# Two silu stretches in place of one in the second layer of a recurrent kernel, and its projection fills at other units

**Profiler page.** One profiled execution on the slowest core, in us unless ns is written; L12 is line 12 of the kernel. 1 busy time (PEld: TensorE's weight loads), 2 busy tenths in 40 slices (PEclk: granted clock), 3 DMA queues, 4 the chain that ended last, 5 costly groups with the idle time before them and its releaser, 6 DMA issues.

```text
span 2497.0 us, 33904 instructions
## 1 busy us (share of the span) xinstructions
PE 1993.4 (80%) x10936; PEld 1438.6 (58%) x10936; DVE 2243.1 (90%) x2395; ACT 1366.3 (55%) x2242; POOL 1567.8 (63%) x740
## 2 busy tenths in 40 slices
PE   6787868878887868777686986978879878798686
PEld 3455646555555646555564765756656566576575
DVE  3699999999999999999998889988898899888995
ACT  3555555546455555546466474574654745647452
POOL 0456666656666666667666666656666566576764
PEclk9897989989897989989698997988979979899787
DMA  1333434334443434334465665646655656566573
GB/s 42 117 132 126 140 116 147 128 119 146 134 136 127 140 115 149 129 121 160 154 216 170 194 219 161 212 163 188 216 168 179 208 175 198 167 203 200 183 236 113
DMA packets 189111, 396.16 MB, mean 159 GB/s; under 512 B 20801, under 2 KB 105089, under 8 KB 188929
## 3 DMA queue, kind: packets, MB, share of 16 engines
q1 hardware_dynamic: 182880, 384.63, 47.9%
q0 software_dynamic: 4096, 8.40, 1.1%
q10 hardware_dynamic: 1952, 0.87, 0.1%
HBM read 370.36 MB, written 23.46 MB: 158 GB/s over the span
## 4 chain that ended last, share of the span: by engine, by line
issue 34%; POOL 27%; PE 18%; DVE 17%; DMA 2%; ACT 1%; POOLq 1%; DVEq 0%; SPq 0%; ACTq 0%
POOL weighted L944 20%; DVE hs L937 6%; DVE b_ps L929 5%; PE y_ps L896 4%; PE side_ps L493 4%; POOL sorted_x L433 2%; POOL sp_t L960 2%; PE b_ps L878 2%; DMA block_x<-sorted_x 1%; POOL g_tok L438 1%; PE side_ps L546 1%; PE side_ps L380 1%; PE side_ps L390 1%; PE side_ps L525 1%; DVE stats L692 1%
## 5 line engine op out<-in xcount | busy, mean ns | idle before, releaser
L944 POOL TENSOR_TENSOR weighted<-hs,c_sb 128x1024 f32<-128x1024 f32 x512 | 1222.3, 2389 | 798.7 <-DVE hs L937 788.4
L937 DVE TENSOR_TENSOR_SCAN hs<-decay,b_ps 128x1024 f32<-128x1024 f32 x512 | 1168.6, 2282 | 23.6 <-POOL weighted L944 3.0
L929 DVE TENSOR_TENSOR b_ps<-u,b_ps 128x1024 f32<-128x1024 f32 x512 | 620.1, 1211 | 136.1 <-PE b_ps L878 125.7
L896 PE MATMUL y_ps<-ident,weighted 128*128 128x128 f32 x4096 | 623.9, 303 | 6.4 <-POOL weighted L944 5.7
L896 PEld LDWEIGHTS y_ps<-ident,weighted 128*128 128x128 f32 x4096 | 556.6, 158 | 96.8 <-issue 31.0
L912 ACT ACTIVATE decay<-dt,A 128x1024 f32<-128x1024 f32 x512 | 585.2, 1146 | 48.1 <-DVE hs L937 47.9
L878 PE MATMUL b_ps<-parts,spread 96*128 96x512 bf16 x1024 | 342.4, 419 | 185.7 <-DVE hs L937 185.4
L878 PEld LDWEIGHTS b_ps<-parts,spread 96*128 96x128 bf16 x1024 | 89.0, 104 | 338.0 <-DVE hs L937 228.8
L493 PE MATMUL side_ps<-xnT,conv_mm 128*128 128x512 f32 x512 | 244.2, 622 | 1.6 <-ACT xnT L584 0.8
L588 ACT ACTIVATE xl<-side_ps,conv_b 128x512 f32<-128x512 f32 x64 | 44.0, 688 | 212.4 <-PE side_ps L493 212.4
L493 PEld LDWEIGHTS side_ps<-xnT,conv_mm 128*128 128x128 f32 x512 | 97.3, 200 | 106.4 <-issue 101.1
(11 more groups left out here) (167 smaller groups left out, 2824.1 us busy)
## 6 DMA issues: line engine op xcount, KB each, us to landing
c_sb<-c_rows SPq DMA_DIRECT2D x512, 512.0 KB, 3.8
expert<-in_experts SPq DMA_DIRECT2D x120, 578.0 KB, 4.8
block_x<-sorted_x SPq DMA_DIRECT2D x120, 64.0 KB, 3.6
sorted_y<-block_y SPq DMA_DIRECT2D x120, 64.0 KB, 3.6
x_tok<-in_x SPq DMA_DIRECT2D x8, 512.0 KB, 4.5
x_back<-in_x SPq DMA_DIRECT2D x8, 512.0 KB, 5.9
x<-x_back SPq DMA_DIRECT2D x8, 512.0 KB, 3.4
x_tok<-x SPq DMA_DIRECT2D x8, 512.0 KB, 4.7
```

What stands on the lines that cost most here:

```text
L896: mm = pe.matmul(y_ps[:, cols], weighted[kr % 4][:, cols], ident[:, :], is_transpose=True, start=(layer == 1 and n == 0 and j % 4 == 0), s ...
L929: dve.tensor_tensor(b_ps[k % 2][:, :], u[:, c, :], b_ps[k % 2][:, :], ALU.mult).then_inc(inject_ready, 1)
L937: dve.tensor_tensor_scan(hs[k % 2][:, :], decay[k % 4][:, :], b_ps[k % 2][:, :], 0.0, ALU.mult, ALU.add)\
L944: pool.tensor_tensor(weighted[k % 4][:, :], hs[k % 2][:, :], c_sb[k % 4][:, :], ALU.mult)\
```

**Timings so far.**

| what | value |
|---|---|
| median of 3 runs (range) | 2491.98 us (2490.94 to 2493.33) |
| profiled execution, its span | 2498.79 us, 2497.0 us |
| VectorE busy | 2243.1 us (90%) |
| TensorE matmul busy | 1993.4 us (80%) |
| GpSimd busy | 1567.8 us (63%) |
| ScalarE busy | 1366.3 us (55%) |
| injections (L929), mean of one | 512, 1211 ns |
| scans (L937), mean of one | 512, 2282 ns |
| idle before the injections, most of it for B from TensorE (L878) | 136.1 us, 125.7 us |

**Computes.**

```python
xn = layernorm(x)
left = silu(causal_conv(xn @ W_left.T) + conv_b)          # "x": 256 channels
delta = clip(softplus(left @ W_delta.T + b_delta), 1e-4, 10)   # "dt"
B, C = left @ W_B.T, left @ W_C.T                         # "proj": 16 states each
h = exp(delta * A) * h + (delta * left) * B               # scan over the tokens
y = sum_n(h * C)
s = (layernorm(y * silu(xn @ W_right.T)) * ln_g + ln_b) @ W_out.T   # the inner silu: "z"
g = silu(expert_ffn(xn))                                  # top expert of 8; "the gate"
x = x + s * g
```

**Patch.** In the second layer the silu of x goes to unit 12; the silus of z and of the gate go to unit 19. The fills dt00 and dt01 go from units 20 and 21 to 16 and 19, proj0 from 22 to 20, proj1 from 23 to 22, dt10 from 24 to 23; the fills of z and of the output move by a unit at most. The steps behind them (the rest of B, the softplus of the first half, u) go one unit earlier, and the gate's product and the final addition two units later. In the first layer both silu stretches stay at unit 12, in one.

```diff
@@ FRONT[1], BACK[1]
-             (11, "x11", 1), (13, "z0", 1), (15, "z1", 1), (16, "z2", 1), (17, "z3", 1), (20, "dt00", 1), (21, "dt01", 1),
-             (22, "proj0", 1), (23, "proj1", 1), (24, "dt10", 1), (25, "dt11", 1)],
+             (11, "x11", 1), (12, "z0", 1), (14, "z1", 1), (16, "dt00", 1), (17, "z2", 1), (18, "z3", 1), (19, "dt01", 1),
+             (20, "proj0", 1), (22, "proj1", 1), (23, "dt10", 1), (25, "dt11", 1)],
-            [(3, "yT0", 1), (5, "yT2", 1), (8, "yT1", 1), (10, "yT3", 1), (12, "out0", 1), (14, "out1", 1)],
+            [(3, "yT0", 1), (5, "yT2", 1), (8, "yT1", 1), (10, "yT3", 1), (13, "out0", 1), (15, "out1", 1)],
-        AFTER_B = [{13, 15, 17, 19, 21, 23, 25}, {3, 8, 13, 15}]
-        BLOCKS_AFTER_B = {20, 21}
+        AFTER_B = [{13, 15, 17, 19, 21, 23, 25}, {3, 8, 14, 16}]
+        BLOCKS_AFTER_B = {14, 20, 21}
-        LAST_BACK = 23
+        LAST_BACK = 24
-        S_GATE, S_Z = (6, 2), (12, 18)
-        S_REST, S_SP, S_U = 24, (22, 26), 26
-        S_ADD = (9, 20)
+        S_GATE, S_SILU_X = (6, 2), (12, 12)
+        S_SILU_Z, S_MUL, S_ADD = (12, 19), 21, (9, 22)
+        S_REST, S_SP, S_U = (24, 23), ((22, 26), (21, 26)), (26, 25)
...
-        def act_silu(act, g, like):
-            if like + 1 < 2 * SEQS:
-                B, q, layer = (g, like), (like + 1) % 2, layer_at(like + 1)
-                for name in (("z2", "z3"), ("z3",))[layer]:
-                    taken(act, B, name)
+        def act_silu(act, g, like, k):
+            f = plan(like)
+            x, z = k == S_SILU_X[f] and like + 1 < 2 * SEQS, k == S_SILU_Z[f]
+            if not x and not z:
+                return
+            B, q, layer = (g, like), (like + 1) % 2, layer_at(like + 1)
+            if x:
+                taken(act, B, "x11")
                 for c in range(CH):
                     i = act.activation(xl[q][:, c, :], xl[q][:, c, :], ACT.Silu)
                 i.then_inc(silu_ready, 1)
+            if z and layer is not None:
+                for name in (("z2", "z3"), ("z3",))[layer]:
+                    taken(act, B, name)
                 for n in range(2):
                     act.activation(zs[q][:, 4 * n:4 * n + 4, :], zs[q][:, 4 * n:4 * n + 4, :], ACT.Silu)
-            if layer_at(like) == 0:
+            if z and layer_at(like) == 0:
...
-            if layer_at(like - 1) == 1:
+            if z and layer_at(like - 1) == 1:
...
             nc.scalar.preload_act_table_set(EXP_LN)
...
-            if layer == 1 and k == S_Z[1] + 1:
+            if layer == 1 and k == S_MUL:
...
-                    if k == S_Z[plan(like)]:
-                        act_silu(act, g, like)
+                    act_silu(act, g, like, k)
```

More of the change, by code:

```diff
@@ L598, in act_front @@
                                ACT.Exp, scale=-1.0).then_inc(done, 1)
-            if k == S_REST + 1:
+            if k == S_REST[layer] + 1:
                 act.wait_ge(rest_ready, g + 1)
@@ L615, in act_front @@
                 n = CH * g + c + 1
-                if k == S_SP[c] + 2:
+                if k == S_SP[layer][c] + 2:
                     act.wait_ge(shifted, n)
                     act.activation(sp_a[c], sp_t, ACT.Exp, scale=-GAMMA).then_inc(low_ready, 1)
-                if k == S_SP[c]:
+                if k == S_SP[layer][c]:
                     if c == 1:
@@ L804, in dve_front @@
                     .then_inc(experts_ready, 1)
-            if k == S_REST:
+            if k == S_REST[layer]:
                 r = RANK if layer == 0 else 0
@@ L810, in dve_front @@
                     .then_inc(rest_ready, 1)
-            if k == S_REST + 2:
+            if k == S_REST[layer] + 2:
                 dve.wait_ge(mid_ready, g + 1)
@@ L819, in dve_front @@
                     dve.scalar_tensor_tensor(sp_e[c], sp_e[c], -LN_ERROR, sp_a[c], ALU.add, ALU.max).then_inc(log_ready, 1)
-                if layer == 1 and k == S_SP[c] + 4:
+                if layer == 1 and k == S_SP[layer][c] + 4:
                     dve.wait_ge(dt_ready, CH * g + c + 1)
                     dve.tensor_scalar(dt[q][:, c, :], dt[q][:, c, :], 1e-4, 10.0, ALU.max, ALU.min).then_inc(clipped, 1)
-            if k == S_U:
+            if k == S_U[layer]:
                 if layer == 1:
@@ L957, in pool_front @@
             for c in range(CH):
-                if k == S_SP[c] + 1:
+                if k == S_SP[layer][c] + 1:
                     pool.wait_ge(low_ln, CH * g + c + 1)
                     pool.tensor_tensor(sp_t, sp_t, sp_a[c], ALU.add).then_inc(shifted, 1)
-                if k == S_SP[c] + 3:
+                if k == S_SP[layer][c] + 3:
                     pool.wait_ge(log_ready, CH * g + c + 1)
```

**Predicted.** Bound: VectorE's injection and scan, unit by unit, waiting on TensorE's spread of B. Of 8.48 us of waits 4 go, unit 12 costs 0.5: 3.5 us a stage, 28 over eight, 2492 - 28 = 2464 us, range 2435 to 2494.

**Effect.** Faster: a run takes 0.55% less time than it did.

The changed kernel takes 2480.8 us (median of 12 runs, 2472.28 to 2492.17) against 2496.19 us for the kernel before (median of 12, 2488.48 to 2503.92). The ratio is 0.9945, interval 0.9926 to 0.9964: about 14 us faster by the ratio, half of the 28 us forecast and inside the range of the times given.

The account below looks back on a forecast made before the run.

Parts of the forecast that it names:

- unit 12 and its neighbours cost 0.5 us a stage: Second layer, around unit 12: the early silu stretch, with decays three units ahead, was to cost 0.5 us a stage.
- the strongest way to a slower kernel: Rival: three costs, 2.3 + 3.8 + 3.1 against 6.2, give +3 us a stage and 2516 us; slower had chance 0.14.
- the fills at units 16 and 19: Rival's first cost: the moved fills dt00 and dt01 each cost a wait like the 1.15 us one, 2.3 together.
- a stretch at unit 12 that idles TensorE: Rival's second cost: ScalarE's early stretch of about 4.6 us idles TensorE as the 3.77 us wait did, 3.8 us.
- a late stretch that keeps half of the first two waits: Rival's third cost: ScalarE's stretch at unit 19 keeps half of the 3.53 and 2.71 us waits, 3.1 us.
- the first two waits: Second layer, latter half of a stage: VectorE's waits of 3.53 and 2.71 us, 6.24 together; 4 expected gone.
- Over eight stages: The gain of 3.5 us a stage was counted for eight stages, 28 us in all.
- the last two: Waits of 1.15 and 1.09 us, where block and fill stand together: partly gone, partly back at 16 and 19, net zero.
- holds TensorE for 3.77 us: ScalarE's stretch of about 7.6 us idles TensorE 3.77 us for an eviction; the dt fill behind takes 3.26 us.
- one more pair, 2.56 us a stage: Added table loads on ScalarE, 2.56 us a stage, taken as harmless because ScalarE isn't the end's bound.

**Why the prediction named the right side and twice the size.**

Here "from scan 12 to 19" is the time between the starts of those two of the 32 scans of a stage, summed over the seven second-layer stages with expert blocks in one trace of each kernel. The early stretch is ScalarE's silu of x at unit 12 with its two table loads, the late one the silus of z and of the gate at unit 19. Filler work is a spread of B made several times over itself.

**Main cause.** The gain is the split of the silus; the moved fills give a little over half of it back. With the kernel before and the split alone the time was 2461.7 us (ratio 0.9876, interval 0.9850 to 0.9903), 19 us under the full change (2480.8 us, ratio 0.9945, 0.9926 to 0.9964). With the full change but z0, z1, the two outputs and the expert block of unit 14 at their old places it was 2472.0 us (ratio 0.9905, 0.9874 to 0.9937). The moved fills without the split weren't run.

**The step that failed: "unit 12 and its neighbours cost 0.5 us a stage", with no price for the moved fills.** From scan 12 to 19 the change cost 16.2 us over the seven stages, 2.3 us each (226.3 against 210.1): the 1.8 us that the forecast left out are 12.6 us over seven stages, where the whole forecast missed by 14. z0's fill came to unit 12, and its eviction put the early silu stretch off by 1.2 us; the expert block's eviction behind the stretch came late, TensorE waited 1.85 to 1.95 us in every stage, and in five of seven its clock was then at the lower level, so that the block's product took 1.8 to 1.9 us and not 1.06 and the injection of unit 16 waited 3.7 to 4.3 us. The sum is smaller than that wait, since two of about 1.1 and 1.3 us before the injections of units 13 and 15 went, in place of which one scan a stage waits 1.0 to 1.4 us for GpSimd. Three runs show the parts: with filler work on TensorE over the wait and nothing else altered, the product ran at full clock and the injection waited 0.5 to 0.9 us in six stages; with the early stretch cut from 4.6 to 2.0 us the wait for ScalarE was gone; with z0, z1, the outputs and that block put back, the silus, dt and projection left where the change put them, the time from scan 12 to 19 was 210.0 us again. So the loss belongs to those five places and not to the split, nor to the moved dt and projection; that of the five it is z0's eviction is read from the timelines and wasn't run alone. As the strongest way to a slower kernel I had named three costs: the fills at units 16 and 19 (2.3 us), a stretch at unit 12 that idles TensorE (3.8), and a late stretch that keeps half of the first two waits (3.1). The second happened, at 1.9 us of idling and for a reason that I hadn't seen; the third came out near its size, 2.2 to 3.4 us in six stages, and the sum of the forecast had allowed for 2.24 of it; of the first there is little, 0.7 to 0.9 us behind the fill at 16 in two stages (0.9 to 1.0 us in four with z0 and its neighbours put back) and none over 0.35 us behind the one at 19.

**"Over eight stages."** It was seven. The stage ahead of the first block stage, which I counted with 3.5 us of gain, has one such wait of 0.51 us before the change, and it lost 3.7 us (143.2 to 146.9): proj0's eviction there stands behind the late stretch, TensorE waits 3.08 us and 2.63 us for the projection's bank, dt10's fill takes 3.48 us and not 1.89, and the injection behind it waits 3.83 us. With the split alone the stage takes 143.2 us.

**What the old waits give back.** The forecast took 4 of the 6.24 us of the first two waits of a stage's latter half as gone, and the last two, 2.24 us, as net zero. That is nearly the right sum. From scan 19 to 28, where those four waits stand, a stage gained 3.6 us (25.5 over seven). But the split alone gains the same there (26.5), so moving dt and proj added next to nothing to it (28.2 with both, and z0 and its neighbours at their old places). In most stages of the changed kernel the injections' waits there came to about 3 us against 8.2; it lost 1.2 us a stage in another place, as one subtraction of VectorE (the rest of B) took 2.6 us on average where it took 1.4.

**What the first of those waits was.** The forecast said that ScalarE's long stretch holds TensorE for 3.77 us, and took the fill of 3.26 us behind it as given. The kernel before with filler work over that gap, and ScalarE unchanged, brought the fill to 1.98 us and the wait of 3.53 us to 1.05: about 2.5 us of it were the clock. That goes with what the split alone did: it cut that gap of TensorE from 2.5 to 3.9 us to 0.4 to 2.0 us, and the injection's wait behind it was gone in six stages of seven.

**The table loads.** I counted one more pair, 2.56 us a stage, as free on ScalarE. With the late pair and its silus replaced by copies the time was 2481.7 us, level with the change. The Trainium skill, "ScalarE: Activation LUTs", section "Table sets: the hidden batching unit", advises to do all calls of one set together. Here the measurement differs: two stretches with twice the loads, each load 1.28 us, beat one stretch by about 31 us (ratio 0.9876). ScalarE had idle time for the loads (busy 55% of the span), and what counted was how long TensorE waited behind the longest stretch.

**What stays open.** The changes in the parts named add up to 6 us (-25.5 + 16.2 + 3.7 - 0.5 for the last stage), the ratio's interval says 9 to 18. The rest lies in the first twelve units of the stages, where all these kernels do the same: 407.6 us in the one trace of before, 395.6 in that of the change, 397.0 to 406.5 in the other six. The same units hold 9.5 of the 10 us between the split alone and the run with z0 and its neighbours put back. There the traces differ by how long TensorE's clock was at 1.2 GHz, 81 us before and 65 in the changed kernel, 63 to 82 in the other six. Whether that is chance or an effect of how the stage ahead ends isn't settled. Filler work at unit 14 and the shorter early stretch also brought only 2 to 3 us in the medians, less than the noise, where the traces show 8 and 10 between scans 12 and 19; in both, TensorE then met the DMA of the block's rows in one stage, which took 35.5 and 35.6 us from scan 12 to 19.

**What to carry to other kernels.**

When a long stretch on one engine is cut in two, look at what is queued right before each piece: an eviction that came ahead of one put it off by 1.2 us here, and the five moves around it cost 16.2 us where the cut had won 25.5. Change one thing at a time: here the half of the change that moved no fill was worth more than the whole. And price a wait of TensorE with the slower work that may follow it, not by its own length; filler matmuls in the gap tell the two apart.

**What the runs showed of the hardware.**

Behind a wait of TensorE of 1.85 to 1.95 us in the changed kernel its clock was at 1.2 GHz in five stages of seven, and in two, with the same instructions ahead of it, it was not (granted clock 0.74 and 1.00 over 13 us of one stage of each kind). Nor does the length of the wait alone tell the two apart: with the split alone one of 1.53 us was followed by the lower level (granted clock 0.78 over 7.6 us, and 3.64 us of waiting before the next injection, where the other six stages have 1.2), and one of 1.68 us was not (granted clock 1.00 over 13 us). The Trainium skill, "TensorE: Matmul & The Clock Gate", section "What's actually happening", says that the gate's monitor runs free of the kernel, so that the point at which the clock changes varies with when the first matmul lands. It says so of the rise at a kernel's start; the stages of two kinds would fit it for the fall, and no run here shows that it is the reason. Matmuls that only write a bank over again held the clock at full through 3.8 us of waiting, and the kernel before took 0.63% less with them (ratio 0.9937, 0.9915 to 0.9959) though they add 126 matmuls.
